# Third expert layer: every token through every expert, or sorted by expert into padded tiles

**Profile.** One profiled execution on the slowest core, in us unless ns is written; L12 is line 12 of the kernel. 1 busy time (PEld: TensorE's weight loads), 2 busy tenths in 40 slices (PEclk: granted clock), 3 DMA queues, 4 the chain that ended last, 5 costly groups with the idle time before them and its releaser, 6 DMA issues.

```text
span 1267.6 us, 20816 instructions
## 1 busy us (share of the span) xinstructions
PE 1011.1 (80%) x6277; PEld 766.7 (60%) x6292; DVE 821.8 (65%) x2015; ACT 603.8 (48%) x1263; POOL 346.7 (27%) x404
## 2 busy tenths in 40 slices
PE   5647989928999767778789999778999999995276
PEld 4436779927777343344446556457888888874154
DVE  6846548845666677777746566567454545588985
ACT  3453257724443576778246665534333323223464
POOL 3197624451000125664231222021111101205200
PEclk8968989968999888989689999979999999995599
DMA  9644457771110001341400000020000010000001
GB/s 288 104 135 131 153 152 225 221 255 37 67 31 1 25 22 49 91 137 58 150 9 18 10 9 8 18 101 26 25 26 24 0 29 25 0 1 1 0 18 50
DMA packets 82274, 86.46 MB, mean 68 GB/s; under 512 B 12236, under 2 KB 75615, under 8 KB 82191
## 3 DMA queue, kind: packets, MB, share of 16 engines
q1 hardware_dynamic: 75662, 68.37, 18.6%
q0 software_dynamic: 6528, 17.04, 4.2%
HBM read 60.52 MB, written 24.85 MB: 67 GB/s over the span
## 4 chain that ended last, share of the span: by engine, by line
PE 55%; DVE 19%; ACT 10%; issue 9%; POOL 3%; DMA 3%; another core or an unknown queue 1%; SPq 1%; DVEq 0%; ACTq 0%; POOLq 0%
PE bank L962 12%; PE bank L983 5%; PE bank L3043 3%; PE bank L1919 2%; PE bank L3084 2%; DVE ln_stat L219 2%; PE bank L2627 2%; PE bank L1945 2%; PE bank L3077 2%; PE bank L2207 1%; PE bank L3028 1%; PE bank L2232 1%; PE bank L3455 1%; DMA f_back<-f_outputs 1%; PE bank L2218 1%
## 5 line engine op out<-in xcount | busy, mean ns | idle before, releaser
L962 PE MATMUL bank<-xhi,whi 128*128 128x512 f32 x256 | 102.0, 398 | 6.0 <-PE bank L983 3.3
L962 PE MATMUL bank<-xlo,whi 128*128 128x512 f32 x256 | 101.0, 395 | 0.0
L962 PE MATMUL bank<-xhi,wlo 128*128 128x512 f32 x256 | 101.0, 394 | 0.0
L877 ACT ACTIVATE ahi<-work 128x512 fp32r<-128x512 f32 x64 | 40.5, 632 | 115.9 <-DVE work L901 115.9
L901 DVE TENSOR_TENSOR work<-work,bank 128x512 f32<-128x512 f32 x64 | 44.0, 688 | 71.6 <-PE bank L962 70.4
L845 POOL TENSOR_TENSOR wlo<-raw,whi 128x1536 fp32r<-128x1536 f32 x8 | 28.1, 3510 | 224.9 <-ACT whi L859 224.9
L983 PE MATMUL bank<-whi,ahi 128*128 128x256 f32 x256 | 73.4, 287 | 13.1 <-DVE alo L903 13.0
L903 DVE TENSOR_TENSOR alo<-work,ahi 128x512 fp32r<-128x512 f32 x64 | 49.2, 768 | 44.7 <-ACT ahi L877 44.7
L874 ACT ACTIVATE work<-bank 128x512 f32<-128x512 f32 x64 | 38.2, 597 | 80.8 <-PE bank L962 80.6
L983 PE MATMUL bank<-wlo,ahi 128*128 128x256 f32 x256 | 72.7, 284 | 0.0
L983 PE MATMUL bank<-whi,alo 128*128 128x256 f32 x256 | 72.7, 284 | 0.0
(11 more groups left out here) (513 smaller groups left out, 2995.1 us busy)
## 6 DMA issues: line engine op xcount, KB each, us to landing
f_got<-f_sorted SPq DMA_DIRECT2D x39, 129.0 KB
f_sorted<-clear_row SPq DMA_DIRECT2D x1, 4992.0 KB, 25.5
f_back<-f_outputs SPq DMA_DIRECT2D x18, 256.0 KB, 4.7
raw<-in_L_ffn_w SPq DMA_DIRECT2D x24, 176.0 KB
tern_raw<-in_L_ffn_gate_w SPq DMA_DIRECT2D x8, 512.0 KB
tern_raw<-in_L_ffn_up_w SPq DMA_DIRECT2D x8, 512.0 KB
tern_raw<-in_L_ffn_down_w SPq DMA_DIRECT2D x8, 512.0 KB
ctx_in<-in_ctx SPq DMA_DIRECT2D x32, 128.0 KB
```

What stands on the lines that cost most here:

```text
L877: act.activation(ahi[0:m, u % 2, :], act32[0:m, u % 2, :], ACT.Copy).then_inc(s.ahi, 1)
L962: mm = pe.matmul(bank[2 * mat + u % 2][0:m, :], up_w(w, slot, mat, c, q), x[:, c, cols], start=j == 0, stop=j == 3 * DC - 1)
```

**Starting point.**

| what | value |
| --- | --- |
| time, median of 3 runs | 1249.22 us |
| span of the profiled execution | 1267.6 us |
| PE (TensorE matmul) busy | 1011.1 us, 80% |
| DVE (VectorE) busy | 821.8 us, 65% |
| ACT (ScalarE) busy | 603.8 us, 48% |
| POOL (GpSimd) busy | 346.7 us, 27% |
| chain that ended last, by engine | PE 55%, DVE 19%, ACT 10%, issue 9% |
| PE busy, 900 to 1100 us | 94.92 and 96.47 us of each 100 |
| POOL busy, 650 to 750 us | 25.97 us of 100 |
| POOL, low half of one group of weights (128x1536) | 3510 ns each, 8 times |

**Reference program.**

```python
def _L2_ffn_ref(x, W1, Wg, W2, Ws1, Wsg, Ws2, gate_w, gate_b, biases):
    NUM_ROUTED, TOP_K, D, H = 7, 3, 256, 256
    def _expert_ffn(x, w1, wg, w2):
        return jax.nn.silu(x @ w1) * (x @ wg) @ w2
    output = _expert_ffn(x, Ws1, Wsg, Ws2)
    gate_probas = jax.nn.softmax(x @ gate_w + gate_b, axis=-1)
    _, topk_idxs = jax.lax.top_k(gate_probas + biases, TOP_K)
    topk_probas = jnp.take_along_axis(gate_probas, topk_idxs, axis=-1)
    topk_probas = topk_probas / jnp.sum(topk_probas, axis=-1, keepdims=True)
    for e in range(NUM_ROUTED):
        w_e = jnp.sum(topk_probas * (topk_idxs == e), axis=-1)
        output = output + _expert_ffn(x, W1[e], Wg[e], W2[e]) * w_e[..., None]
    return output
...
x = x + jnp.tanh(g_xattn[2]) * _L2_xattn_ref(_layernorm(x), ctx_2048, ctx_2048, ...)
x = x + jnp.tanh(g_ffn[2]) * _L2_ffn_ref(_layernorm(x), ...)
```

**Modification.** The third expert layer takes the sorted form. Its routed weights are loaded and split beside the second attention, all on GpSimd, and stay on chip; the shared expert runs over all tokens while VectorE makes the sorting tables; then 54 tiles of 128 rows run through the expert that owns them, with a gather and a scatter each; then three rows per token are read back and added. Areas of the fourth layer's weights move. The dense form is removed.

```diff
@@ constants @@
-L2_EXPERTS = 3400
-L3_ATTENTION = 7200
+L2_WEIGHTS = 11800
+L3_SMALL = 6144
+L3_FREE = 7700
...
@@ gated_experts (the dense form, used by this layer alone) is removed whole; make_router keeps its lean form @@
-        def gated_experts(name, sublayer, split, turn, gate, before, done, experts, top, router_args, chunks, outputs, groups, load, up_width, down_chunks, more_steps=()):
...
@@ vector_choose: gives way to the shared expert at three places @@
-            def vector_choose(dve):
+            def vector_choose(dve, between=lambda x: None):
...
+                    between(0)
...
+                        between(k + 1)
...
@@ the second attention @@
-                with sp.Fori(1, TILES // RING) as i:
+                layer2_weights.sync_first(sp)
+                for i in range(1, TILES // RING):
                     for k in range(RING):
                         sp.wait_ge(s.ctx_ps, (i - 1) * (RING // PT) + k // PT + 1)
-                        sp.dma_start(ctx_in[:, k, :], tiles[ds(i * RING + k, 1)].rearrange("o p d -> p (o d)")).then_inc(ctx_here[k], 16)
+                        sp.dma_start(ctx_in[:, k, :], tiles[i * RING + k]).then_inc(ctx_here[k], 16)
+                layer2_weights.sync_late(sp)
 
             def gpsimd(pool):
...
-                with pool.Fori(1, PARTS) as h:
+                for h in range(1, PARTS):
                     biased(h)
                     keys(h)
+                    layer2_weights.gpsimd(pool, h - 1)
...
@@ layer2_experts @@
-            EXPERTS = 7
-
-            def load(sp, n, raw_up, raw_down, signal):
-                for mat, (routed, shared) in enumerate((("L2_ffn_W1", "L2_ffn_Ws1"), ("L2_ffn_Wg", "L2_ffn_Wsg"), ("L2_ffn_W2", "L2_ffn_Ws2"))):
-                    w = io[shared] if isinstance(n, int) and n == 0 else io[routed][ds(n - 1, 1)].rearrange("o a b -> (o a) b")
-                    sp.dma_start(raw_down if mat == 2 else raw_up[:, mat], w.rearrange("(c p) h -> p c h", p=P)).then_inc(signal, 16)
-            load.count = 3
-
-            return gated_experts("f2", 5, 2, 2, gates[:, 6:7], before, done, EXPERTS, 3,
-                                 (False, io["L2_ffn_gate_w"], io["L2_ffn_gate_b"], io["L2_ffn_biases"]),
-                                 chunks=[(0, P), (P, P)], outputs=[[(0, 0, P)], [(0, 0, P)]], groups=EXPERTS + 1,
-                                 load=load, up_width=2 * P, down_chunks=2)
+            E, K, I = 7, 3, 256
+            IC = I // P
+            NT = K * TILES + E - 1
+            UP_COLS, DOWN_AT = 2 * I, DC * 2 * I
+            EACH = DOWN_AT + IC * D
+            UNITS = BLOCKS * IC
+            STAGES, PIECES = 5, 3
+            PIECE = EACH // PIECES
+            GATHERS = 8
+            GATE = gates[:, 6:7]
...
+            rhi = over("f2_rhi", work_at, L2_WEIGHTS, [P, E * EACH], F32R)
+            rlo = over("f2_rlo", work_at, L2_WEIGHTS + E * EACH, [P, E * EACH], F32R)
+            staging = over("f2_staging", xhi_at, 0, [P, STAGES, EACH])
...
+            def load(sp, up_gate_down, to, signal):
+                up = to[:, 0:DOWN_AT].rearrange("p (c m i) -> p c m i", c=DC, m=2)
+                for mat in range(2):
+                    sp.dma_start(up[:, :, mat, :], up_gate_down[mat].rearrange("(c p) i -> p c i", p=P)).then_inc(signal, 16)
+                down = to[:, DOWN_AT:].rearrange("p (c d) -> p c d", c=IC)
+                sp.dma_start(down, up_gate_down[2].rearrange("(c p) d -> p c d", p=P)).then_inc(signal, 16)
+            LOADS = 3 * 16
+
+            def routed(sp, e, signal):
+                load(sp, [io[name][e] for name in ("L2_ffn_W1", "L2_ffn_Wg", "L2_ffn_W2")], staging[:, e % STAGES, :], signal)
+
+            def sync_first(sp):
+                for e in range(STAGES):
+                    routed(sp, e, p.raw)
+
+            def sync_late(sp):
+                for e in range(STAGES, E):
+                    sp.wait_ge(p.lo, (e - STAGES + 1) * PIECES)
+                    routed(sp, e, p.raw_late)
+
+            def gpsimd_weights(pool, e):
+                if e < STAGES:
+                    pool.wait_ge(p.raw, STAGES * LOADS)
+                else:
+                    pool.wait_ge(p.raw_late, (E - STAGES) * LOADS)
+                for h in range(PIECES):
+                    here, there = slice(e * EACH + h * PIECE, e * EACH + (h + 1) * PIECE), slice(h * PIECE, (h + 1) * PIECE)
+                    pool.tensor_copy(rhi[:, here], staging[:, e % STAGES, there]).then_inc(p.hi, 1)
+                for h in range(PIECES):
+                    here, there = slice(e * EACH + h * PIECE, e * EACH + (h + 1) * PIECE), slice(h * PIECE, (h + 1) * PIECE)
+                    pool.wait_ge(p.hi, e * PIECES + h + 1)
+                    pool.tensor_tensor(rlo[:, here], staging[:, e % STAGES, there], rhi[:, here].bitcast(F32), ALU.subtract).then_inc(p.lo, 1)
+
+            layer2_weights.sync_first, layer2_weights.sync_late, layer2_weights.gpsimd = sync_first, sync_late, gpsimd_weights
+
...
+            def sync(sp):
+                router.sync(sp)
+                sp.wait_ge(*before)
+                load(sp, [io[name] for name in ("L2_ffn_Ws1", "L2_ffn_Wsg", "L2_ffn_Ws2")], raw_s[:, :], p.shared)
+                for i in range(BLOCKS):
+                    sp.wait_ge(norm.xn, (norm.first + i) * BT + BT)
+                    sp.dma_start(tokens.rearrange("(i k p) d -> i p k d", k=BT, p=P)[i], through[i % 2][:, :, :]).then_inc(p.kept[i % 2], 16)
+                sp.wait_ge(s.up, 2)
+                layer3_lead.sync(sp)
+                layer3_lead.sync_sizes(sp)
+                sync_combine(sp, K, NT, outputs, y_back, s, gone_up_to)
+
+            def gpsimd(pool):
+                pool.wait_ge(*before)
+                pool.sem_clear(late.range)
+                router.gpsimd(pool)
+                norm.gpsimd_stats(pool)
+                pool.wait_ge(p.hi0, 1)
+                pool.tensor_tensor(slo[:, :], raw_s[:, :], shi[:, :].bitcast(F32), ALU.subtract).then_inc(p.lo0, 1)
+
+                def low(u):
+                    pool.wait_ge(p.ahi, u + 1)
+                    pool.tensor_tensor(whole_lo[:, u % 2, :], act_s[:, u % 2, :], whole_hi[:, u % 2, :].bitcast(F32),
+                                       ALU.subtract).then_inc(p.alo, 1)
+                for u in range(UNITS):
+                    low(u)
+                pool.wait_ge(p.slots, 2)
+                for i in range(2):
+                    pool.wait_ge(p.kept[i], 16 * 2)
+
+                def gather(j):
+                    if j >= FLIGHT:
+                        pool.wait_ge(sent[j % FLIGHT], sent_up_to(j - FLIGHT))
+                    if j >= GATHERS:
+                        pool.wait_ge(s.in_ps, j - GATHERS + 1)
+                    pool.indirect_dma_start(got[:, j % GATHERS, :], None, tokens,
+                                            bass.IndirectOffsetOnAxis(ap=sorter.token[:, j:j + 1], axis=0)).then_inc(sent[j % FLIGHT], 16)
+                for j in range(GATHERS):
+                    gather(j)
+                for j in range(NT):
+                    pool.wait_ge(s.out, j + 1)
+                    pool.indirect_dma_start(outputs, bass.IndirectOffsetOnAxis(ap=sorter.dest[:, j:j + 1], axis=0),
+                                            y_out[:, j % OUT_RING, :], None).then_inc(gone[j % FLIGHT], 16)
+                    if j + GATHERS < NT:
+                        gather(j + GATHERS)
+
...
+                for j in range(NT + 2):
+                    if j < NT:
+                        act.wait_ge(s.up, j + 1)
+                        if j >= 2:
+                            act.wait_ge(s.act, j - 1)
+                        act.activation(silu[:, j % 2, :], bank[2 + j % 2][:, 0:I], ACT.Silu).then_inc(s.silu, 1)
+                    if 1 <= j <= NT:
+                        i = j - 1
+                        act.wait_ge(s.turn_ps, i + 1)
+                        if i >= 2:
+                            act.wait_ge(s.down, i - 1)
+                        act.activation(aT_hi[:, i % 2].rearrange("p c n -> p (c n)"), bank[4 + i % 2][:, 0:IC * P], ACT.Copy).then_inc(s.ahi, 1)
+                    if j + 2 < NT:
+                        scalar_in(act, j + 2)
+                    if j >= 2:
+                        i = j - 2
+                        act.wait_ge(s.down, i + 1)
+                        if i >= OUT_RING:
+                            act.wait_ge(gone[i % FLIGHT], gone_up_to(i - OUT_RING))
+                        act.activation(y_out[:, i % OUT_RING, :], bank[6 + i % 2][:, 0:D], ACT.Copy).then_inc(s.out, 1)
+                    if j in SIZES_AT:
+                        layer3_lead.scalar_size(act, SIZES_AT.index(j))
+
+            SIZES_AT, SIGNS_AT = (16, 18), tuple(range(26, 42, 2))
+
...
+            def vector(dve):
+                dve.wait_ge(*before)
+                norm.vector_means(dve)
+                for i in range(BLOCKS):
```

(144 more changed lines are left out.)

450 lines of the change are left out of this document (149 added, 301 removed).

**Estimate beforehand.** TensorE was taken to set the dense layer's pace. First tile at 910 us, a 140 us loop, 5 us stall and 36 us tail end the stage near 1091 instead of 1146; attention adds some 3 us: 1197 us, 1178 to 1218.

**Outcome.** Change in run time: -5.1%.

The changed kernel takes 1185.2 us (median of 4 runs, 1182.27 to 1190.26) against 1249.08 us: ratio 0.9486, 95% interval 0.9469 to 0.9504, so 63.9 us less. Its profiled execution spans 1188.5 us.

The account below looks back on a forecast made before the run.

Parts of the forecast that it names:

- The tile, 2.6 us, and the loop, 140 us: Third expert layer's sorted loop: TensorE needs about 2.5 us a tile, taken as 2.6 us; 54 tiles make 140 us.
- The second half of that step: Sorted loop: GpSimd's gather and scatter for each tile, with semaphores, run at about the same pace as TensorE's 2.5 us.
- The first routed tile, 82 us after the layer norm: Before the loop: VectorE's one-hot tables, choices and places put the first routed tile at about 910 us instead of 887.
- The slow start of TensorE: Entry to the sorted loop: about 5 us lost in the entry and a slow start of TensorE, included in the 910 us.
- The tail, 36 us: After the loop: last scatter and read back about 12 us, then 48 additions with statistics about 24 us.
- A stall of 5 us from the fourth layer's weight steps inside the loop: Sorted loop: the layer-3 weight steps inside it may stall it for some 5 us.
- The end of the dense stage, 1146 us: Third expert layer before the change: its end at 1146 us, against which the sorted stage's end near 1091 us was set.
- the 55 us stated: Third expert layer: the stage ends near 1091 us instead of 1146, 55 us less.
- The splitting beside the attention, 50 us of GpSimd and 3 us on the path: Second attention: weight splitting adds about 50 us of GpSimd work (42 pieces); contention may lengthen the attention by some 3 us.
- The slower side, 3.6 us a tile and 15 us more attention: Loop and attention: GpSimd's splitting and indirect transfers hold up both stages, giving about 1262 us; slower had chance 0.05.

**Why the prediction was right.**

It forecast 1197 us (1178 to 1218) and faster with a chance of 0.94; measured were 1185.2 us. Main cause: routed work for 54 sorted tiles of 128 rows instead of 112 tiles' worth of dense work, each only somewhat dearer (2.56 us against 2.25). Before, seven routed groups took 36 us each, 258 us with the last additions. After, the sorted loop takes 142 us from the first tile's matmuls to the last scatter. What sorting adds around the loop takes back 54 of these 115 us, and the stage as a whole falls from 320.7 to 259.1 us.

- **The tile, 2.6 us, and the loop, 140 us.** Right: 2.56 us and 142 us. It was built from the first expert layer's tile with the up matmuls widened: 1.40 us for the six of 512 columns and 0.72 us for the six down matmuls, as forecast. The second half of that step, GpSimd at about the same pace, was right too. With one product of the up matmul left out the layer fell by only 3.4 to 4.7 us, with the scatters replaced by plain stores by 0.7 to 2.0 us, with both by 24.9 to 26.2 us and the kernel to 1162.2 us. So two engines limit the loop at once.
- **The first routed tile, 82 us after the layer norm (910 against 828 us).** Measured 80.2 and 79.2 us in two traces. It had been put down to table work on VectorE. VectorE's work is on the path: leaving out 4.95 us of its additions there brings the tile forward by 2.7 to 3.8 us, though no run left out the tables. But 3 to 5 us were order, not work: multiplying the last tables before the shared expert's last product, and turning the result into places at once, brought the kernel from 1186.2 to 1180.8 us, measured side by side. That the sum came out nearly right without this term is in part luck. The slow start of TensorE that it allowed for did come: the first two tiles' up matmuls took 2.92 and 2.50 us instead of 1.40.
- **The tail, 36 us: 12 us for the last scatter and the read-back, 24 us for the additions.** Measured 36.5 us from the last scatter to the next norm: 8.2 us to the first addition, 2.9 us of waiting for the second part of the read-back, and 25.4 us of VectorE's additions and statistics, 1.51 us a tile.
- **A stall of 5 us from the fourth layer's weight steps inside the loop.** This did not come: TensorE was busy 130.00 of 130 us in the loop, those steps included. It is the largest part of the 12 us by which the forecast was too slow.
- **The end of the dense stage, 1146 us.** That is the end of its last addition; the next norm, to which the forecast sum reaches, starts at 1148.7 us. The same terms give 2.7 us more gain than the 55 us stated.
- **The splitting beside the attention, 50 us of GpSimd and 3 us on the path.** GpSimd's work was 38.5 us: the high half is a cast of 0.61 us a piece, not 1.17 us as the subtraction's row suggested. The attention grew by 0.8 us in one trace, and not at all in a second one (195.1 against 196.0 us). With the high halves made twice, 12.9 us more, it took 195.5 us. GpSimd had the room.
- **The slower side, 3.6 us a tile and 15 us more attention.** It fell on both counts; GpSimd's transfers were 0.97 us and 0.99 us with 0.30 us behind each, together 2.56 us, no more than TensorE's tile.

The remaining 3.3 us (63.9 measured, 60.6 by the stages of the two traces) are the spread of the executions: the changed kernel's times spread over 8 us, its profiled execution was the slowest of four, and a second trace of it gives 63.8 us for the same stages. The trace of the kernel before was 18 us longer than its timed runs, and 17 us of that lie in the second expert layer, whose work the change does not touch.

**What to carry to other kernels.**

Sorting pays when the fall in tiles outweighs dearer tiles and the fixed work around them: here 112 x 2.25 us became 54 x 2.56 us plus the sort and a 36 us tail, and nearly half of the possible gain (54 of 115 us) went there. Before a loop is tuned, add up each engine's period for one turn, the 0.30 us between two indirect transfers included: where two engines agree, relieving one of them gives little until the other is relieved too (3.4 to 4.7 us and 0.7 to 2.0 us here, against 25 us for both). Look at the order of the last few steps before a loop's first turn and put what starts the transfers first; that gave 5.4 us here for moving a few lines, where sharing out additions over three engines gave none that could be measured: VectorE kept the same 1.5 us a tile or so, because its operations took longer while GpSimd added.

**What was not expected of the hardware.**

Some operations of VectorE and GpSimd slow each other by a factor of about two or more when they run at the same time, in both directions. The normalising operation took 862 ns on average beside the splitting and 408 ns without it; an addition took 0.94 us beside GpSimd's additions and 0.41 us else; and a subtraction of 128x512 on GpSimd, 1.29 us else, took 3.58 us under VectorE's table operations, one of which took 2.04 us in place of 1.06. Not every pair does so: the same addition took 0.41 us beside GpSimd's memset. The subtraction in GpSimd's timeline of the changed kernel:

```profile
864.07 3.58 POOL L2901 TENSOR_TENSOR f_alo<-f_hidden,f_ahi 128x512 fp32r<-128x512 f32 x1 [5.39 <-ACT f_ahi L2965]
870.38 1.29 POOL L2901 TENSOR_TENSOR f_alo<-f_hidden,f_ahi 128x512 fp32r<-128x512 f32 x1 [2.73 <-ACT f_ahi L2965]
```

TensorE's pause before the loop seems to cost twice, once as idle time and once as slower matmuls behind it: it was busy 4.53 of the 11 us from 878 to 889, the granted clock of the next 8 us was 0.56 of full speed, near the lower of its two levels (1.2 of 2.4 GHz), and the first tile's six up matmuls took 2.92 us and the second tile's 2.50 us instead of 1.40. From 897 us on the clock was 1.00.
